# Second feed-forward of a macaron block: its first rows prepared inside attention's last two tiles

## The chip, the cores and the metric

One core of a Trainium2 chip (trn2) runs the whole program. The metric is the device time in microseconds, the median of three runs: 2588.49 us (2587.66 to 2588.99). Engines: TensorE (PE in the rows, PEld for its weight loads), VectorE (DVE), ScalarE (ACT), GpSimd (POOL) and SyncE (SP), which issues all DMAs.

## The reference

A macaron block on x of 4 x 2048 rows of 256 numbers: half a feed-forward, sparse attention, half a feed-forward.

```python
x = x + 0.5 * ffn(layernorm(x), Wr, W1, b1, W2, b2)
x = x + attn(layernorm(x), w_qkv, b_qkv, w_o, b_o, w_iq, b_iq, w_ik, b_ik, w_iw, b_iw)
x = x + 0.5 * ffn(layernorm(x), Wr, W1, b1, W2, b2)

def ffn(x, ...):        # the last of 8 experts, weighted with its router probability
    probs = softmax(x @ Wr.T)
    h = gelu(x @ W1[7] + b1[7])
    return (h @ W2[7] + b2[7]) * probs[:, 7:8]

def attn(x, ...):       # 4 index heads pick 64 keys for each query
    index_scores = einsum('bhqk,bqh->bqk', relu(einsum('bqhd,bkd->bhqk', iq, ik)), iw)
    top_idx = top_k(index_scores, 64)
    return softmax(Q @ K.T * scale, over top_idx alone) @ V @ w_o.T + b_o
```

## The kernel before

All matmuls are made of three products of a high and a low part in fp32r ("three"), so each operand is split: ScalarE or VectorE writes the high part, VectorE subtracts it for the low part.

Three phases follow each other, each a block of its own with one instruction list per engine. At the end of a block every engine drains, and all wait for each other. The first (ffn_project_phase) does the first feed-forward and attention's projections. The second (attention_phase) goes over 64 row tiles of 128 queries. The third (ffn_phase, phase "c") goes over 16 groups of 512 rows (GR), four row tiles each.

**Attention** is a pipeline over three row tiles. In tile(i) TensorE makes the index scores of row tile i + 1 (score_unit, eight units of a head and half of the keys), the logits of i - 1 and i - 2, and the transposes and value products of i - 2. ScalarE makes the relus of the scores, the sign that marks what is left out (left_out), a flag that says whether the selection has to be redone (check_result, tile redo), the exponentials and the high parts of the probabilities (high, pTh). VectorE picks the best 64 scores (MAX8 and MATCH_REPLACE8), masks the logits a quarter at a time (mask: quarters 0 and 1 after it has read the flag into a register and branched on it in checked, then 2 and 3), takes the maximum (negative_maximum), makes the low parts (low, pTl) and the output rows (output, x2t). GpSimd sums the weighted scores. SyncE loads and stores; its list for a tile ends with the load of x1 for row tile i - 1 and the store of x2 for row tile i - 2. The last two entries of the pipeline, tile(NT) and tile(NT + 1) with NT = 64, have no scores left to make: they finish row tiles 62 and 63. The scores lie in one PSUM tensor of four banks, two for each parity of the unit. Behind the last store SyncE waits until all stores of x2 have landed (line 1524), and only then the block ends.

**The second feed-forward** starts with its first group: SyncE loads xa(0), xr(0) and xa(1) (rows for the normalisation, rows for the residual); VectorE takes statistics (row_stats, L1233 and L1236), GpSimd the inverse deviation (inverse_std, L1207 and L1209), VectorE normalises (L1242), TensorE transposes into tp (L1113), ScalarE and VectorE split into xTh and xTl (L1179 and L1248). Then body(g) on each engine: TensorE makes the router product (rp), eight up products (hp), the transposes of group g + 1 and the down products (yp); ScalarE the Gelu; VectorE splits the hidden rows, prepares group g + 1 in between, and adds the residual.

The order of the work is written out by hand in each engine's list; semaphores count what is done. SBUF and PSUM are given out in the order of the declarations, and freed at a phase's end.

Of the kernel before, what the change touches and what calls it, by code (L numbers as in the profile page):

```python
# [14 lines left out]
P = 128  # L15
# [11 lines left out]
GR = 512  # L27
# [23 lines left out]
class Tensors:  # L51
    pass
# [19 lines left out]
def macaron_kernel(nc, d):  # L72
# [11 lines left out]
    with ExitStack() as outer:  # L84
# [33 lines left out]
        attention_phase(nc, d, w)  # L118
        ffn_phase(nc, d, w, "c", d.x2, d.out)
# [876 lines left out]
def ffn_phase(nc, d, w, phase, src, dst):  # L996
# [3 lines left out]
    with ExitStack() as ctx:  # L1000
# [9 lines left out]
        xa = buf("xa", [P, RT, D])  # L1010
        xr = buf("xr", [P, RT, D])
        xn = buf("xn", [P, RT, D])
        xTh = buf("xTh", [P, DC, GR], FP32R)
        xTl = buf("xTl", [P, DC, GR], FP32R)
# [10 lines left out]
        st = buf("st", [P, RT, 6])  # L1025
        mv = buf("mv", [P, RT, 2])
        ve = buf("ve", [P, RT])
        rstd = buf("rstd", [P, RT])
# [3 lines left out]
        tp = bank("tp", [P, DC, GR])  # L1032
# [5 lines left out]
        xa_loaded = count("xa_loaded")  # L1038
        xr_loaded = count("xr_loaded")
        stats = count("stats")  # L1040
        rstd_set = count("rstd_set")
        xn_set = count("xn_set")
        xT_done = count("xT_done")
        xTh_set = count("xTh_set")
        xTl_set = count("xTl_set")
# [20 lines left out]
        @block.sync  # L1066
        def _(sp):
            def at(v):

                return v if isinstance(v, int) else sp.snap(v)  # L1070

            def load_xa(g):
                row = at(g * GR)
                if not isinstance(g, int) or g > 0:
                    sp.wait_ge(xn_set, at(g * RT))
                sp.dma_start(xa[:], row_tiles(src, row)).then_inc(xa_loaded, 16)

            def load_xr(g):
                row = at(g * GR)
                if not isinstance(g, int) or g > 0:  # L1080
                    sp.wait_ge(xo_set, at(g * RT))
                sp.dma_start(xr[:], row_tiles(src, row)).then_inc(xr_loaded, 16)

            def store_xo(g):
                row = at(g * GR)
                sp.wait_ge(xo_set, at((g + 1) * RT))
                sp.dma_start(row_tiles(dst, row), xo[:]).then_inc(xo_stored, 16)

            def body(g, more=2):
                if more > 1:  # L1090
                    load_xa(g + 2)
                if more > 0:
                    load_xr(g + 1)
                store_xo(g)

            load_xa(0)
            load_xr(0)
            load_xa(1)
            body(0)
            body(1)  # L1100
            with sp.Fori(2, NG - 2) as g:
                body(g)
            body(NG - 2, more=1)
            body(NG - 1, more=0)
            sp.wait_ge(xo_stored, NG * 16)

        @block.tensor
        def _(pe):
# [58 lines left out]
            transposes(0, xn, xn_set, tp, xT_done)  # L1167
# [7 lines left out]
        def _(act):  # L1175
# [20 lines left out]
            split_high(0, tp, xT_done, xTh, xTh_set)  # L1196
# [7 lines left out]
        def _(pool):  # L1204
# [7 lines left out]
            inverse_std(0, stats, mv, ve, rstd, rstd_set)  # L1212
# [6 lines left out]
        def _(dve):  # L1219
# [95 lines left out]
def attention_phase(nc, d, w):  # L1315
# [13 lines left out]
    with ExitStack() as ctx:  # L1329
# [41 lines left out]
        zp = bank("zp", [P, 2, HALF])  # L1371
# [9 lines left out]
        x2_stored = count("x2_stored")  # L1381
# [23 lines left out]
        const_set = count("const_set")  # L1405
        block = ctx.enter_context(nc.Block())

        @block.sync
        def _(sp):
# [66 lines left out]

            def tile(i, b, j, parity, started=2, more=2, first=False, last=False):
# [46 lines left out]
            sp.wait_ge(x2_stored, NT * 16)  # L1524

        @block.tensor
        def _(pe):
# [7 lines left out]
            def score_unit(i, n):  # L1535
# [8 lines left out]
                for k in range(2):  # L1544
                    keys = slice(half * HALF + k * KN, half * HALF + (k + 1) * KN)
                    for part in range(2):
                        ins = pe.matmul(zp[:, n % 2, k * KN:(k + 1) * KN], iq[:, part, head, :], ik[:, keys],  # L1547
                                        start=(part == 0), stop=(part == 1))
# [37 lines left out]
            def check(i):  # L1586
# [6 lines left out]
                pe.matmul(pt[0:1, 0:1], cnt[:, 1:2], heavy[:], start=False, stop=True).then_inc(check_done, 1)  # L1593

# [52 lines left out]
            tile(NT, 0)  # L1647
            tile(NT + 1, 1)

        @block.scalar  # L1650
        def _(act):
            def relu(i, n):
# [8 lines left out]
                act.activation(relus[:, head, keys], zp[:, n % 2, :], ACT.Relu).then_inc(relu_set, 1)  # L1661
# [83 lines left out]
            tile(NT, 0)  # L1745
            tile(NT + 1, 1)

        @block.gpsimd
        def _(pool):
# [36 lines left out]
            with pool.Fori(1, NT // 2) as pair:  # L1786
                weigh(2 * pair, 0)
                weigh(2 * pair + 1, 1)

        @block.vector  # L1790
        def _(dve):
# [122 lines left out]

            def tile(i, parity):
# [119 lines left out]
```

## Time and profile before

| | |
|---|---|
| median of three runs | 2588.49 us |
| the profiled execution | 2589.12 us |
| its span, first to last instruction | 2587.3 us |
| mean granted clock of TensorE | 0.987 |
| busy: PE, PEld | 2416.6 (93%), 2028.0 (78%) |
| busy: DVE, ACT, POOL | 1999.3 (77%), 1731.8 (67%), 1398.5 (54%) |
| first feed-forward and projections | about 0 to 707.7 |
| attention | about 707.7 to 2161.9 |
| second feed-forward | about 2161.9 to 2587.3 |

The busy shares are those of the whole span. The page also cuts the span in 40 slices, with the busy tenths of each engine and the clock that TensorE was granted; the boundary between attention and the second feed-forward lies in the slice from 2134 to 2199, the 34th, the only one behind the 12th in which the clock is below 9 tenths. Times below are counted from the start of the span. A row of a timeline or a chain has the start and the length in microseconds, then the engine, the line, the operation and the tiles, and in brackets how long the engine was idle ahead of it and what ended that. Line numbers are those of the kernel before.

### The profile page before, as it was taken

What the parts mean: (1) busy time and instruction counts of PE and PEld (TensorE: products, weight loads), DVE (VectorE), ACT (ScalarE), POOL (GpSimd) and SP (SyncE); (2) the same over time, 40 slices, a digit from 0 to 9 for tenths busy, and PEclk for the clock granted to TensorE, in tenths of its full rate; (3) what the DMA queues carried; (4) which work ended last, traced back from release to release, by engine and by line L of the source; (5) the groups of instructions that cost most, each with busy time, mean ns of one, the idle gap of its engine ahead of it and who ended that gap; (6) DMA issues with size and microseconds to landing.
All of it is one profiled execution on the core that took longest, in us unless ns stands there. A gap on an engine that the chain in (4) does not pass through costs nothing. (4 is left out here: it accounts for less than half of the span.)

```text
span 2587.3 us, 51829 instructions
## 1 busy us (share of the span) xinstructions
PE 2416.6 (93%) x14316; PEld 2028.0 (78%) x14316; DVE 1999.3 (77%) x8829; ACT 1731.8 (67%) x2267; POOL 1398.5 (54%) x914
## 2 busy tenths in 40 slices
PE   7999999999579999999999999999999987999999
PEld 5887878788457787888887878888777876888888
DVE  6777787777458888888888888888888884666665
ACT  5454554545278888888888888888888863334343
POOL 3223323232478888888888888888888850000000
PEclk9999999999889999999999999999999998999999
DMA  4347465665941111341112511114311111212121
GB/s 124 92 145 195 122 182 147 166 159 150 241 156 50 45 49 49 103 140 45 45 44 64 178 49 49 49 49 129 114 49 48 45 33 39 66 57 65 57 67 47
DMA packets 222991, 239.52 MB, mean 93 GB/s; under 512 B 34784, under 2 KB 167904, under 8 KB 222944
## 3 DMA queue, kind: packets, MB, share of 16 engines
q1 hardware_dynamic: 222944, 238.96, 32.9%
q8 instruction: 21, 0.34, 0.1%
q14 instruction: 26, 0.21, 0.0%
HBM read 142.30 MB, written 96.60 MB: 92 GB/s over the span
## 5 line engine op out<-in xcount | busy, mean ns | idle before, releaser
L1547 PE MATMUL zp<-ik,iq 128*128 128x512 f32 x2048 | 568.3, 405 | 93.8 <-DMA iq<-iq_scratch 66.5
L1661 ACT ACTIVATE relus<-zp 128x1024 f32<-128x1024 f32 x512 | 514.3, 1019 | 66.1 <-PE zp L1547 64.1
L1547 PEld LDWEIGHTS zp<-ik,iq 128*128 128x128 f32 x2048 | 360.9, 190 | 182.1 <-issue 83.4
L1819 DVE MAX8 cand<-sc 128x8 f32<-128x32 f32 x4096 | 401.7, 187 | 0.1
L1779 POOL TENSOR_TENSOR u<-u,relus 128x1024 f32<-128x1024 f32 x127 | 306.1, 2410 | 18.2
L1774 POOL TENSOR_TENSOR u<-u,relus 128x1024 f32<-128x1024 f32 x127 | 305.5, 2405 | 18.2
L1771 POOL TENSOR_TENSOR u<-u,tie 128x1024 f32<-128x1024 f32 x127 | 304.6, 2398 | 10.6
L1668 ACT ACTIVATE relus<-relus,iw 128x1024 f32<-128x1024 f32 x256 | 295.4, 1154 | 12.2
L1531 PE MATMUL op<-v,pTh 128*128 128x256 f32 x1024 | 300.4, 293 | 0.1
L1533 PE MATMUL op<-v,pTh 128*128 128x256 f32 x1024 | 287.7, 281 | 0.0
L1532 PE MATMUL op<-v,pTl 128*128 128x256 f32 x1024 | 287.5, 281 | 0.0
L1803 DVE TENSOR_TENSOR pTl<-pt,pTh 128x512 fp32r<-128x512 f32 x256 | 175.8, 687 | 132.0 <-ACT pTh L1675 131.8
L1207 POOL TENSOR_TENSOR vec<-mvc,epsilon 128x4 f32<-128x4 f32 x16 | 4.5, 284 | 400.3 <-DVE mvc L1236 400.3
L1531 PE MATMUL lp<-kT,qT 128*128 128x512 f32 x512 | 209.7, 410 | 0.9 <-DVE mx L1879 0.8
L1533 PE MATMUL lp<-kT,qT 128*128 128x512 f32 x512 | 202.1, 395 | 0.0
L1767 POOL TENSOR_TENSOR gate<-ones 128x1 f32<-128x1 f32 x127 | 84.7, 667 | 216.5 <-DVE sc L1811 206.3
L1532 PE MATMUL lp<-kT,qT 128*128 128x512 f32 x512 | 201.7, 394 | 0.0
L1531 PEld LDWEIGHTS op<-v,pTh 128*128 128x128 f32 x1024 | 193.7, 189 | 7.9 <-issue 0.3
L1532 PEld LDWEIGHTS op<-v,pTl 128*128 128x128 f32 x1024 | 194.1, 190 | 5.0
L1675 ACT ACTIVATE pTh<-pt 128x512 fp32r<-128x512 f32 x256 | 153.4, 599 | 63.4 <-PE pt L1558 58.1
L1533 PEld LDWEIGHTS op<-v,pTh 128*128 128x128 f32 x1024 | 193.4, 189 | 0.0
L746 POOL TENSOR_TENSOR iqla<-iqfa,iqha 128x512 fp32r<-128x512 f32 x32 | 40.9, 1296 | 251.1 <-DVE xTla L831 243.0
(212 smaller groups left out, 6576.8 us busy)
## 6 DMA issues: line engine op xcount, KB each, us to landing
iq<-iq_scratch SPq DMA_DIRECT2D x128, 256.0 KB, 3.8
qT<-qT_scratch SPq DMA_DIRECT2D x64, 256.0 KB, 2.7
kT<-kT_scratch SPq DMA_DIRECT2D x64, 256.0 KB, 4.0
v<-v_scratch SPq DMA_DIRECT2D x32, 512.0 KB, 5.9
xaa<-in_x SPq DMA_DIRECT2D x16, 512.0 KB, 3.5
xra<-in_x SPq DMA_DIRECT2D x16, 512.0 KB, 6.3
csa<-in_cs_t SPq DMA_DIRECT2D x16, 512.0 KB, 6.2
x_scratch<-xoa SPq DMA_DIRECT2D x16, 512.0 KB, 5.5
```

What stands on the lines that cost most here:

```text
L1531: pe.matmul(to, lh, rh, start=start, stop=False)
L1532: pe.matmul(to, ll, rh, start=False, stop=False)
L1533: return pe.matmul(to, lh, rl, start=False, stop=stop)
L1547: ins = pe.matmul(zp[:, n % 2, k * KN:(k + 1) * KN], iq[:, part, head, :], ik[:, keys], start=(part == 0), stop=(part == 1))
L1661: act.activation(relus[:, head, keys], zp[:, n % 2, :], ACT.Relu).then_inc(relu_set, 1)
L1668: act.activation(relus[:, head, keys], relus[:, head, keys], ACT.Copy, scale=iw[:, parity, head:head + 1]).then_inc(weighted, 1)
L1675: act.activation(pTh[:, c % 2, :], pt[:], ACT.Copy).then_inc(pth_set, 1)
L1771: pool.tensor_tensor(u[:, keys], u[:, keys], tie[:], ALU.add).then_inc(pool_step, 1)
L1774: pool.tensor_tensor(u[:, keys], u[:, keys], relus[:, 2, keys], ALU.add).then_inc(pool_step, 1)
L1779: pool.tensor_tensor(u[:, keys], u[:, keys], relus[:, 1, keys], ALU.add).then_inc(u_set, 1)
L1803: dve.tensor_tensor(pTl[:, c % 2, :], pt[:], f32(pTh[:, c % 2, :]), ALU.subtract).then_inc(ptl_set, 1)
L1819: n = step(dve.max(ranks[:, g, :], quads[:, g // (BLOCK // GRP), g % (BLOCK // GRP), :, :]))
```

## The change

The preparation of group 0 of the second feed-forward leaves that phase and goes into attention's last two tiles. Rows 0 to 511 of x2 have been stored by then for a long time.

- SyncE: in the list of row tile 63, in front of the load of x1 for row tile 62, load_first_rows: it waits for four stores of x2 and for the last score unit, then loads 512 rows into xa.
- VectorE: in tile(NT), between low(62, 3) and the reading of the flag for row tile 63, first_rows: statistics, a wait for GpSimd, four normalised row tiles. After the negated maximum of row tile 63, first_low: the two low parts.
- GpSimd: behind its loop, the two operations of the inverse deviation.
- TensorE: between tile(NT) and tile(NT + 1), first_transposes: eight transposes. ScalarE: at the same place, first_high: two copies.
- Buffers that both phases use are declared around both: xn and four small tiles are new there (4,256 bytes a partition, ahead of attention's own buffers), xa lies in the index queries iq, xTh and xTl in the index keys ik. The scores' even bank pair is now tp, which both phases share; the odd pair is a tensor of its own.
- Seven semaphores and x2_stored live across both phases.
- The wait for all stores of x2 leaves attention. In the next phase SyncE loads xa(1) first, then waits for the stores, then loads xr(0).

```diff
@@ macaron_kernel
-        attention_phase(nc, d, w)
-        ffn_phase(nc, d, w, "c", d.x2, d.out)
+        with ExitStack() as rest:
+            w.xn = sb(rest, nc, "xn_turned", [P, RT, D])
...
+            w.tp = psum(rest, nc, "tp_shared", [P, DC, GR])
+            w.xa = f32(w.iq[:].rearrange("p a h q -> p (a h q)")).rearrange("p (r d) -> p r d", r=RT)
+            w.xTh, w.xTl = (w.ik[:, part * DC * GR:(part + 1) * DC * GR].rearrange("p (c n) -> p c n", c=DC)
+                            for part in range(2))
...
+            w.x2_stored = sem(rest, nc, "att_x2_stored")
+            attention_phase(nc, d, w)
+            ffn_phase(nc, d, w, "c", d.x2, d.out)
@@ ffn_phase, sync
-            load_xa(0)
+            load_xa(1)
+            sp.wait_ge(w.x2_stored, NT * 16)
             load_xr(0)
-            load_xa(1)
             body(0)
@@ ffn_phase, tensor, scalar, gpsimd, vector
-            transposes(0, xn, xn_set, tp, xT_done)
-            split_high(0, tp, xT_done, xTh, xTh_set)
-            inverse_std(0, stats, mv, ve, rstd, rstd_set)
-            dve.wait_ge(xa_loaded, 16)
-            row_stats(0, xa, st, mv, stats)
-            normalise(0, xa, mv, rstd, rstd_set, stats, xn, xn_set)
-            split_low(0, tp, xTh, xTh_set, xTl, xTl_set)
-            clear_steps()
@@ attention_phase
-        zp = bank("zp", [P, 2, HALF])
+        zp = [w.tp[:].rearrange("p c n -> p (c n)"), bank("zp_odd", [P, HALF])[:]]
@@ sync
+            def load_first_rows():
+                sp.wait_ge(x2_stored, RT * 16)
+                sp.wait_ge(z_done, NT * NU)
+                sp.dma_start(w.xa, d.x2[0:GR, :].rearrange("(r p) d -> p r d", p=P)).then_inc(xa_loaded, 16)
...
+                if j == TB - 1 and last:
+                    load_first_rows()
                 if started > 0:
                     load_x1(i - 1)
...
             store_x2(NT - 1)
-            sp.wait_ge(x2_stored, NT * 16)
@@ tensor
+            def first_transposes():
+                pe.wait_ge(relu_set, NT * NU)
+                for r in range(RT):
+                    pe.wait_ge(xn_set, r + 1)
+                    for c in range(DC):
+                        ins = pe.transpose(w.tp[:, c, r * P:(r + 1) * P], w.xn[:, r, c * P:(c + 1) * P], w.ident[:])
+                        if r == RT - 1:
+                            ins.then_inc(xT_done, 1)
...
             tile(NT, 0)
+            first_transposes()
             tile(NT + 1, 1)
@@ scalar
+            def first_high():
+                for c in range(DC):
+                    act.wait_ge(xT_done, c + 1)
+                    act.activation(w.xTh[:, c, :], w.tp[:, c, :], ACT.Copy).then_inc(xTh_set, 1)
...
             tile(NT, 0)
+            first_high()
             tile(NT + 1, 1)
@@ gpsimd, behind the loop
+            pool.wait_ge(stats, RT)
+            pool.tensor_tensor(w.ve[:], w.mv[:, :, 1], w.epsilon[:], ALU.add).then_inc(pool_step, 1)
+            pool.wait_ge(pool_step, 1)
+            pool.tensor_tensor(w.rstd[:], w.ve[:], w.mhalf[:], ALU.pow).then_inc(rstd_set, 1)
+            pool.sem_clear(pool_step)
@@ vector
+            def first_rows():
+                dve.wait_ge(xa_loaded, 16)
+                last = [step(dve.bn_stats(w.st[:, r, :], w.xa[:, r, :])) for r in range(RT)]
+                for r in range(RT):
+                    dve.wait_ge(dve_step, last[r])
+                    dve.bn_aggr(w.mv[:, r, :], w.st[:, r, :]).then_inc(stats, 1)
+                dve.wait_ge(rstd_set, 1)
+                dve.wait_ge(stats, RT)
+                for r in range(RT):
+                    dve.tensor_scalar(w.xn[:, r, :], w.xa[:, r, :], w.mv[:, r, 0:1], w.rstd[:, r:r + 1],
+                                      ALU.subtract, ALU.mult).then_inc(xn_set, 1)
+
+            def first_low():
+                for c in range(DC):
+                    dve.wait_ge(xTh_set, c + 1)
+                    dve.tensor_tensor(w.xTl[:, c, :], w.tp[:, c, :], f32(w.xTh[:, c, :]),
+                                      ALU.subtract).then_inc(xTl_set, 1)
...
                 if live(i):
                     groups = group_best(mine, range(24, 48))
+                if isinstance(i, int) and i == NT:
+                    first_rows()
                 if live(i - 1):
                     checked(i - 1, sc[:, 1 - parity, :])
...
                     negative_maximum(i - 1)
+                if isinstance(i, int) and i == NT:
+                    first_low()
```

## Rows read from the trace of the kernel before

**Rows 1.** Chain that ended last, merged pieces: start us, length us, what.

```profile
2161.92 3.86 DMA xac<-x_scratch
2165.80 1.41 DVE stc L1233 x4
...
2173.14 0.60 PE rpc L1120
...
2187.96 1.10 PE tpc L1113 x8
```

**Rows 2.** SyncE's timeline, stores of x2 for row tiles 60 and 63: start us, length us, what.

```profile
2111.61 0.43 SPq L1475 DMA_DIRECT2D x_scratch<-x2t  x1
...
2159.81 0.34 SPq L1475 DMA_DIRECT2D x_scratch<-x2t  x1
```

**Rows 3.** Instructions of line 1329, the phase boundary: engine, count, ns, start us.

```profile
L1329 SPq COMPARE_BRANCH  x1: 38/38/38, 2161.5 to 2161.5; - x1
...
L1329 PEldq EVENT_SEMAPHORE  x1: 51/51/51, 2161.9 to 2161.9; - x1
```

**Rows 4.** VectorE's timeline at attention's end and the next phase's start: start, length, idle before.

```profile
2118.90 2.34 DVE L1819 MAX8 cand<-sc 128x8 f32<-128x32 f32 x24
2121.62 0.06 DVE L1878 MEMSET dve_gate<- 1x1 f32 x1 [0.38 <-issue]
...
2136.25 0.69 DVE L1803 TENSOR_TENSOR pTl<-pt,pTh 128x512 fp32r<-128x512 f32 x1 [1.38 <-ACT pTh L1675]
2140.22 0.06 DVE L1878 MEMSET dve_gate<- 1x1 f32 x1 [3.27 <-ACT redo L1698]
...
2143.59 0.69 DVE L1879 CUSTOM_DVE_ANT_0 pr<-lp,left 128x512 f32<-128x512 f32 x1 [2.00 <-issue]
...
2168.90 1.38 DVE L1242 TENSOR_SCALAR xnc<-xac,mvc,rstdc 128x256 f32<-128x256 f32 x4 [1.42 <-POOL rstdc L1209]
```

**Rows 5.** ScalarE's timeline in the same stretch.

```profile
2120.15 0.25 ACT L1698 ACTIVATE redo<-pt,due 1x1 int32<-1x1 f32 x1 [0.38 <-PE pt L1593]
...
2138.88 0.25 ACT L1698 ACTIVATE redo<-pt,due 1x1 int32<-1x1 f32 x1 [0.38 <-PE pt L1593]
2145.89 2.00 ACT L1679 ACTIVATE pr<-pr,nm 128x2048 f32<-128x2048 f32 x1 [6.76 <-DVE nm L1885]
...
2172.27 1.28 ACT L1182 ACT_TABLE_LOAD   x1
```

**Rows 6.** TensorE's timeline in the same stretch.

```profile
2119.88 0.19 PE L1592 MATMUL pt<-ones,cnt 128*1 128x1 f32 x2 [1.59 <-ACT left L1687]
...
2138.60 0.19 PE L1592 MATMUL pt<-ones,cnt 128*1 128x1 f32 x2 [1.59 <-ACT left L1687]
...
2141.12 0.77 PE L1531 MATMUL lp<-kT,qT 128*128 128x512 f32 x1
...
2144.54 0.39 PE L1533 MATMUL lp<-kT,qT 128*128 128x512 f32 x1
...
2158.93 0.28 PE L1533 MATMUL op<-v,pTh 128*128 128x256 f32 x1
```

**Rows 7.** Four stretches: us, busy (count) of PE, PEld, DVE, ACT, POOL, PEclk, DMA, GB/s.

```profile
2113.00:2121.00 8.00, 5.25 (x44) 4.83 (x45) 8.00 (x53) 3.73 (x7) 0.00 (x0) 1.00 0.02 8
2139.00:2140.00 1.00, 1.00 (x8) 1.00 (x8) 0.00 (x0) 0.13 (x1) 0.00 (x0) 0.72 0.00 0
2142.00:2143.00 1.00, 1.00 (x4) 0.76 (x4) 0.00 (x0) 0.00 (x0) 0.00 (x0) 0.58 0.00 0
2173.00:2177.00 4.00, 3.86 (x10) 2.00 (x11) 0.08 (x1) 1.34 (x3) 0.00 (x0) 0.50 0.13 45
```

**Rows 8.** Timeline at the boundary in front of attention, GpSimd's first operation.

```profile
707.75 0.10 POOL L1750 MEMSET ones<- 128x1 f32 x1 [10.33 <-POOLq L129]
```

**Rows 9.** Instructions of line 129, the same boundary.

```profile
L129 PEldq EVENT_SEMAPHORE  x1: 51/51/51, 707.7 to 707.7; - x1
```

**Rows 10.** Score matmuls of attention, line 1547: count, ns, first and last start.

```profile
L1547 PE MATMUL zp<-ik,iq x2048: 387/393/796, 710.1 to 2102.4; 128*128 128x512 f32 x187
```

More of the change, by code:

```diff
@@ L51, with __init__ @@
 class Tensors:
-    pass
+    def __init__(self):
+        self.signals = {}
 def sb(ctx, nc, name, shape, dt=FP32):
@@ L117, in macaron_kernel @@
             ffn_project_phase(nc, d, w)
-        attention_phase(nc, d, w)
-        ffn_phase(nc, d, w, "c", d.x2, d.out)
+        with ExitStack() as rest:
+            w.xn = sb(rest, nc, "xn_turned", [P, RT, D])
+            w.st = sb(rest, nc, "st_first", [P, RT, 6])
+            w.mv = sb(rest, nc, "mv_first", [P, RT, 2])
+            w.ve = sb(rest, nc, "ve_first", [P, RT])
+            w.rstd = sb(rest, nc, "rstd_first", [P, RT])
+            w.tp = psum(rest, nc, "tp_shared", [P, DC, GR])
+            w.xa = f32(w.iq[:].rearrange("p a h q -> p (a h q)")).rearrange("p (r d) -> p r d", r=RT)
+            w.xTh, w.xTl = (w.ik[:, part * DC * GR:(part + 1) * DC * GR].rearrange("p (c n) -> p c n", c=DC)
+                            for part in range(2))
+            for name in ("xa_loaded", "stats", "rstd_set", "xn_set", "xT_done", "xTh_set", "xTl_set"):
+                w.signals[name] = sem(rest, nc, name + "_c")
+            w.x2_stored = sem(rest, nc, "att_x2_stored")
+            attention_phase(nc, d, w)
+            ffn_phase(nc, d, w, "c", d.x2, d.out)
 def ffn_project_phase(nc, d, w):
@@ L1008, in count @@
             return sem(ctx, nc, name + "_" + phase)
-        xa = buf("xa", [P, RT, D])
+        xa, xn, xTh, xTl = w.xa, w.xn, w.xTh, w.xTl
+        st, mv, ve, rstd, tp = w.st, w.mv, w.ve, w.rstd, w.tp
         xr = buf("xr", [P, RT, D])
-        xn = buf("xn", [P, RT, D])
-        xTh = buf("xTh", [P, DC, GR], FP32R)
-        xTl = buf("xTl", [P, DC, GR], FP32R)
         hf = buf("hf", [P, 2, GR])
@@ L1024, in ffn_phase @@
         pr = buf("pr", [P, RT])
[L1025 to L1028, printed above, removed]
         table = buf("table", [P, 1])
@@ L1031, in ffn_phase @@
         xo = buf("xo", [P, RT, D])
-        tp = bank("tp", [P, DC, GR])
         hp = bank("hp", [P, 2, GR])
@@ L1036, in ffn_phase @@
         rt = bank("rt", [P, RT, E])
-        xa_loaded = count("xa_loaded")
+        xa_loaded = w.signals["xa_loaded"]
         xr_loaded = count("xr_loaded")
[L1040 to L1045, printed above, removed]
+        stats = w.signals["stats"]
+        rstd_set = w.signals["rstd_set"]
+        xn_set = w.signals["xn_set"]
+        xT_done = w.signals["xT_done"]
+        xTh_set = w.signals["xTh_set"]
+        xTl_set = w.signals["xTl_set"]
         router_done = count("router_done")
@@ L1380, in attention_phase @@
         x1_loaded = count("x1_loaded")
-        x2_stored = count("x2_stored")
+        x2_stored = w.x2_stored
         z_done = count("z_done")
@@ L1405, in attention_phase @@
         const_set = count("const_set")
+        xa_loaded, stats, rstd_set = w.signals["xa_loaded"], w.signals["stats"], w.signals["rstd_set"]
+        xn_set, xT_done = w.signals["xn_set"], w.signals["xT_done"]
+        xTh_set, xTl_set = w.signals["xTh_set"], w.signals["xTl_set"]
         block = ctx.enter_context(nc.Block())
@@ L1546, in score_unit @@
                     for part in range(2):
-                        ins = pe.matmul(zp[:, n % 2, k * KN:(k + 1) * KN], iq[:, part, head, :], ik[:, keys],
+                        ins = pe.matmul(zp[n % 2][:, k * KN:(k + 1) * KN], iq[:, part, head, :], ik[:, keys],
                                         start=(part == 0), stop=(part == 1))
@@ L1660, in relu @@
                         act.wait_ge(s_set, (i - 1) * 2 + half + 1)
-                act.activation(relus[:, head, keys], zp[:, n % 2, :], ACT.Relu).then_inc(relu_set, 1)
+                act.activation(relus[:, head, keys], zp[n % 2], ACT.Relu).then_inc(relu_set, 1)
             def weight(i, head, half, parity):
```

## Prediction, before the run

> **What bounds the kernel now.** First the chain that ended last, in order of time: it runs backwards from the end through the second feed-forward on TensorE with no gap, and then leaves TensorE at one place, between attention's last output and the first matmul of the next phase [rows 1]. The load of the first 512 rows is issued at 2161.92 and lands 3.86 us later; statistics, the inverse deviation on GpSimd, the normalised rows, eight transposes and the two splits follow, and the router's first matmul starts at 2173.14. For all that time TensorE has no matmul of the feed-forward. Second, SyncE's own row and the rows of the phase boundary [rows 2, 3]: the last store of x2 is issued at 2159.81 and takes 0.34 us of SyncE, until 2160.15; SyncE's branch is at 2161.5, after the wait for the store to land, and the engines are let go at 2161.9. Third, the timelines of VectorE, ScalarE and TensorE over attention's last two tiles [rows 4 to 6]: tile 64 of the pipeline (it finishes row tile 62) and tile 65 (it finishes row tile 63, the last) have no scores to make, so every engine waits for the next in turn. Whatever goes into a wait that ends anyway is free there, and whatever makes one end later moves the end of attention one for one.
>
> **Taken away.** Between the end of SyncE's last store issue and TensorE's first matmul lie now 2173.14 - 2160.15 = 12.99 us. What stays of it after the change is the boundary itself, 2161.9 - 2161.5 = 0.4 us [rows 3], and the first instruction behind it: at the boundary in front of attention GpSimd's first operation began at 707.75, where the engines were let go at 707.7 [rows 8, 9]; I take 0.1. So 12.99 - 0.5 = **12.5 us off the path**: 1.35 of waiting for the store (2160.15 to 2161.5), the rest the load and its processing. The wait for the store now stands on SyncE ahead of the load of the first residual rows alone; behind it on SyncE are that load and the loads and stores of later groups. The residual rows are wanted when the first down products are done, later than the transposes that follow the group's up matmuls, and these came at 2187.96, 14.8 us after the router [rows 1]; nobody waits. The load of group 1 stands ahead of that wait, is issued about 0.1 us after the boundary and needs 3.86 us like the first one; VectorE wants it after the second hidden split, that is after 18 matmuls (3.5 us at full clock, taking half of what ten took at 0.50 [rows 7]), a Gelu and two steps of its own; TensorE wants what comes of it only 14.8 us in. Hidden. The ScalarE table load for Gelu used to run under the last split; it now begins at the boundary and takes 1.28 [rows 5], while the router's six matmuls take 1.2 to 2.3. Hidden, or a few tenths late at a place where TensorE has two banks to fill before it waits.
>
> **Added, SyncE.** One load, in the list of row tile 63 ahead of the x1 load of tile 62. Its two waits (four x2 stores, all 512 score units) are true when SyncE gets there, right after a store that it issues at 2111.61 [rows 2]: the last score matmul started at 2102.4 [rows 10]. The x1 load behind it waits for the next output, a whole tile later, so 0.4 us of issue costs nothing. With 3.86 us to land the rows are there at 2116, 20 us before VectorE reads them.
>
> **Added, VectorE, first_rows.** It stands after low(62, 3), which ends at 2136.25 + 0.69 = 2136.94, in a gap of 3.27 us until mask(63, 0) at 2140.22 [rows 4]. Its length is that of the same work in the next phase: from the first statistics at 2165.80 to the end of the four normalised rows at 2168.90 + 1.38 = 2170.28, so 4.48 us with GpSimd's step in the middle [rows 1, 4]. It ends at 2141.42, 1.20 after the mask began before. Is the test of the redo flag (a load into a register and a branch) added to that? ScalarE wrote the flag until 2138.88 + 0.25 = 2139.13 and the mask followed 1.09 later. One tile earlier the flag was there at 2120.40 and the mask began at 2121.62, also 1.22 later, though MAX8 work ran until 2118.90 + 2.34 = 2121.24 [rows 4, 5]: the test runs beside queued work of VectorE. The four normalisations begin at 2136.94 + 3.10 = 2140.04, so 1.1 to 1.2 of test ends before 2141.42. I take **mask(63, 0) 1.2 us later**; 2.3 if the test comes after them.
>
> **Added, TensorE, first_transposes.** The logits of quarter 2 began at 2141.12 [rows 6], right behind values(62, 3). The eight transposes now come between: 1.10 us at full clock [rows 1], by halving the clock 2.2. The last two need the last normalised row (2141.42), so the logits start at 2142.3 to 2143.3. They also need mask(63, 0), which ends at 2142.2, so the two delays lie beside each other and don't add. VectorE sat idle 2.00 us before mask 2 waiting for these logits [rows 4], so TensorE sets the pace here. The twelve logits took 2141.12 to 2144.93 [rows 6], nearly half of it at half clock. By the row of ten matmuls in 3.86 us at clock 0.50 [rows 7] twelve take 4.6 at half and 2.3 at full clock. Bounds for the end of the logits: 2142.3 + 2.3 + 0.2, no later than now, and 2143.3 + 4.6 + 0.2 = 2148.1, **3.2 later**. I take **1.2**, the shift of the start with the same mixture of clocks, as the granted clock was low from 2139 to 2142.8 (0.72 and 0.58 in the slices that hold its fall and its rise) [rows 7] and TensorE has no less to do there than before. Everything after it, the exponential (2145.89 [rows 5]), four rounds of transpose, split and values, and the output, is one chain and shifts with it.
>
> **Added at no cost.** first_high on ScalarE: two activations of 512 columns, about 1.1 us in all as an estimate from 2.00 for 2,048 columns, between the flag (2139.13) and the exponential (2145.89) [rows 5]. first_low on VectorE: two subtractions of the shape of low, 2 x 0.69 = 1.4 us [rows 4], after the negated maximum; the exponential that starts there lasts 2.00 us on ScalarE and VectorE has nothing to do until it is over. Without these covers they would cost 1.1 and 1.4. GpSimd has no work left in this stretch; its two operations are inside the 4.48. The score bank's even half, the index queries and keys are reused, not moved; the score matmuls and relu read the same shapes.
>
> **The clock.** The first ten matmuls of the feed-forward ran at 0.50 of the clock, that is 1.2 GHz, after 10 us of idleness and eight short transposes [rows 7]: 3.86 us that would be 1.9 at 2.4 GHz. Now TensorE's pause shrinks to 2160.6 - (2158.93 + 0.28) = 1.4 us [rows 6]. Two pauses of 1.59 us in this stretch stand for what follows: after that of 2119.88 the clock stayed at full, after that of 2138.60 it fell at once (0.72 in 2139 to 2140) [rows 6, 7]. So between nothing and **1.9 us** is gained; I take the middle, 0.9.
>
> **Sum** against the profiled execution: -12.5 + 1.2 - 0.9 = -12.2; 2587.3 of span becomes 2575.1, its time 2589.12 becomes 2576.9. The median of the runs shown is 0.6 below that execution: **2576.3**.
>
> **Rivals.** (1) *The last tile gives more back.* The transposes stand between values and logits at half clock and the clock is not raised until the logits are over: +3.2 instead of +1.2, and the feed-forward still starts at half clock: -12.5 + 3.2 = -9.3, 2579.2. For it: TensorE is idler in 2137 to 2143 than anything else here. Against it: from 2139 to 2142.3 it is busy as before. 0.2.
> (2) *TensorE starts late behind the boundary.* Before, its first instruction of the phase waited 7 us for data, which hid any cost of getting at new code; GpSimd's row at the earlier boundary shows 0.05 us, TensorE's own is not in the trace [rows 8, 9]. If its instructions had to be brought first, that would be a transfer; the quickest one here, the last store, took 2159.81 to 2161.5, 1.7 us [rows 2, 3], so -12.2 + 1.7 = -10.5, 2578.0. 0.08. The Trainium skill ("Runtime: NRT & Kernel Launch", section Instruction fetch mechanics) says that a taken branch to a target outside the pages already held forces a transfer before execution goes on; by that rule this rival holds, and no row before tells whether TensorE's target is held.
> (3) *Slower: attention's loop pays for the new layout.* Five small tiles (4,256 bytes a partition) now lie ahead of attention's buffers, so kT, v, relus, sc and all else move. The change breaks even when each of the 64 row tiles gets 12.2 / 64 = 0.19 us longer. VectorE makes 64 MAX8 a tile at 2.34 / 24 = 0.098 each [rows 4]; 5 ns more on each is 0.32 a tile, +20.5 in all, 2597. For it: VectorE is busy nearly all of a tile. Against it: nothing in the trace ties a duration to a place, and the shapes are the same. 0.04.
> (4) *It doesn't do what it says*: the first rows are ready late, or something else holds group 0, such as the second group's load. Then the wait moves into the first group, gaining only the 1.35 us of the store plus a little, 2587. The margins above (20 us and 2 us) are against it. 0.03.
>
> **How the numbers follow.** Forecast 0.65 (2574 to 2578), rivals 0.2, 0.08, 0.04, 0.03. The range: at the low end nothing given back and the whole clock gained, 12.5 + 1.9 = 14.4, less 0.5 for the spread of runs: 2573.6. At the high end 12.5 - 3.2 - 1.7 = 7.6 off: 2580.9. What a measurement can tell from no change is 0.2%, 5.2 us, so faster means under 2583.3: forecast and rivals 1 and 2, 0.93; same 0.03; slower 0.04.
>
> **What would show it.** In the profile after: no wait on the load in front of the router; SyncE's last store and the router's first matmul 0.6 us apart (rival 2: 2 us or more); mask(63, 0) 4.5 us after low(62, 3) instead of 3.3, and the last output 1.2 later against the one of row tile 61 (rival 1: 3); granted clock of the first matmuls above 0.5; the distance between attention's first and last output but two as before (rival 3: 20 us more). The forecast is wrong if the distance of store and matmul stays above 3 us or if the period of the loops moves.

## Result and profile after

The changed kernel takes 2571.68 us (median of 4 runs, 2570.64 to 2572.34) against 2588.07 of the kernel before (2585.69 to 2588.99). The ratio is 0.9937, with a 95% interval of 0.9924 to 0.9949: 16.4 us less, where 12.2 were forecast, and 1.9 us under the low end of the range. Measured again in 5 runs beside other kernels, it was 0.9948 (0.9934 to 0.9961) of the kernel before, 15.0 us less. The two intervals overlap: the change is faster by some 15 to 16 us.

The chain of the changed kernel, start and length in us. The first row answers to the router's first matmul in rows 1; the transposes of the later groups mark the period of the second feed-forward.

```profile
2161.87 0.40 PE rpc L1127
...
2175.18 0.90 PE tp_shared L1120 x8
...
2200.51 0.91 PE tp_shared L1120 x8
...
2225.85 0.91 PE tp_shared L1120 x8
...
2276.55 0.91 PE tp_shared L1120 x8
...
2301.46 0.91 PE tp_shared L1120 x8
```

No load, no statistics and no split stand in front of the router any more [rows 1], and its first matmul comes 11.3 us earlier. But there is more in these rows: the groups follow each other after 25.34 us (2200.51 to 2225.85), one of them after 24.91 (2276.55 to 2301.46). The kernel before, in the same view, has 25.50:

```profile
2213.49 1.07 PE tpc L1113 x8
...
2238.99 1.07 PE tpc L1113 x8
```

The boundary after, SyncE's timeline, with the last store of x2 and the load of group 1 [rows 2]:

```profile
2161.08 0.34 SPq L1477 DMA_DIRECT2D x_scratch<-x2t  x1
2161.82 0.39 SPq L1083 DMA_DIRECT2D iq<-x_scratch  x1
```

and the instructions of the boundary's line, 1328 now [rows 3]:

```profile
L1328 SPq DRAIN  x1: 124/124/124, 2161.5 to 2161.5; - x1
...
L1328 PEldq EVENT_SEMAPHORE  x1: 51/51/51, 2161.8 to 2161.8; - x1
```

The store's issue ends at 2161.42 and the router starts at 2161.87, 0.45 us later: 0.5 was forecast.

VectorE's timeline in attention's last two tiles [rows 4]:

```profile
2136.72 0.69 DVE L1832 TENSOR_TENSOR pTl<-pt,pTh 128x512 fp32r<-128x512 f32 x1 [1.38 <-ACT pTh L1693]
2137.33 1.40 DVE L1946 BATCH_NORM_STATS2 st_first<-iq 128x6 f32<-128x256 f32 x4
...
2140.41 1.38 DVE L1953 TENSOR_SCALAR xn_turned<-iq,mv_first,rstd_first 128x256 f32<-128x256 f32 x4 [1.41 <-POOL rstd_first L1816]
...
2141.74 0.06 DVE L1907 MEMSET dve_gate<- 1x1 f32 x1
...
2146.34 0.16 DVE L1914 TENSOR_REDUCE nm<-mx 128x1 f32<-128x4 f32 x1
2146.41 1.28 DVE L1959 TENSOR_TENSOR ik<-tp_shared,ik 128x512 fp32r<-128x512 f32 x2
...
2160.57 0.48 DVE L1927 SCALAR_TENSOR_TENSOR x2t<-op,rinv_t,x1t 128x256 f32<-128x256 f32 x1 [1.83 <-PE op L1541]
```

low(62, 3) to mask(63, 0) is 2141.74 - 2136.72 = 5.02 us instead of 3.97: 1.05 later, and the test of the flag is not added to the normalised rows. TensorE's timeline over the same time [rows 6]:

```profile
2140.97 1.32 PE L1608 MATMUL tp_shared<-ident,xn_turned 128*128 128x128 f32 x8
2142.56 0.47 PE L1539 MATMUL lp<-kT,qT 128*128 128x512 f32 x1 [0.27 <-DVE mx L1908]
```

and the granted clock (the number behind the busy times) in four stretches [rows 7]:

```profile
2139.00:2141.00 2.00, 1.87 (x17) 1.69 (x17) 0.59 (x3) 0.25 (x1) 1.22 (x2) 1.00 0.00 0
...
2147.00:2149.00 2.00, 0.32 (x2) 0.32 (x3) 0.76 (x3) 1.63 (x2) 0.00 (x0) 0.69 0.00 0
...
2151.00:2155.00 4.00, 3.79 (x21) 3.79 (x21) 1.24 (x3) 0.60 (x1) 0.00 (x0) 0.55 0.21 66
...
2161.00:2165.00 4.00, 3.13 (x14) 2.07 (x15) 0.05 (x1) 2.20 (x4) 0.00 (x0) 1.00 0.55 154
```

The clock does not fall at 2139 this time, falls before 2149 and stays at half until about 2154.6 (0.55 over 2151 to 2155), and is at its full 2.4 GHz when the feed-forward starts.

**Where the 16.8 us of span (2587.3 to 2570.5) are**, each a distance within one trace:

| stretch | before | after | difference |
|---|---|---|---|
| start to the output of row tile 61 | 2130.65 | 2131.12 | +0.47 |
| output of 61 to output of 63 | 28.65 | 29.45 | +0.80 |
| output of 63 to the router's first matmul | 13.84 | 1.30 | -12.54 |
| that matmul to the same of group 1 | 27.26 | 25.36 | -1.90 |
| from there to the end | 386.90 | 383.27 | -3.63 |

The last row is the one that no term of the forecast had. The first is the spread between executions: attention started 2.8 us earlier in this trace (704.99 against 707.75) and took 3.2 longer from there to that output (1426.1 against 1422.9); in a second trace of the changed kernel it took 1421.0.

### The profile page after: what moved, and what is told of

Read it like the earlier page. It is cut to its first block and busy times, and to the rows that moved or that the text cites. A ratio compares the mean times of both kernels' runs of the same rounds, so it can differ in the third digit from the quotient of the medians.

```text
span 2570.5 us, 51829 instructions
## 1 busy us (share of the span) xinstructions
PE 2408.9 (94%) x14316; PEld 2022.8 (79%) x14316; DVE 1997.8 (78%) x8829; ACT 1730.4 (67%) x2267; POOL 1395.3 (54%) x914
## 5 line engine op out<-in xcount | busy, mean ns | idle before, releaser
L1555 PE MATMUL tp_shared<-ik,iq 128*128 128x512 f32 x1024 | 293.3, 408 | 91.9 <-DMA iq<-iq_scratch 68.7
L1795 POOL TENSOR_TENSOR u<-u,tie 128x1024 f32<-128x1024 f32 x127 | 304.2, 2395 | 10.6
L1679 ACT ACTIVATE relus<-tp_shared 128x1024 f32<-128x1024 f32 x256 | 261.5, 1022 | 63.9 <-PE tp_shared L1555 63.8
L1686 ACT ACTIVATE relus<-relus,iw 128x1024 f32<-128x1024 f32 x256 | 295.3, 1154 | 12.2
L1555 PEld LDWEIGHTS tp_shared<-ik,iq 128*128 128x128 f32 x1024 | 179.8, 190 | 148.2 <-issue 85.6
L1555 PE MATMUL zp_odd<-ik,iq 128*128 128x512 f32 x1024 | 286.4, 401 | 4.6 <-ACT relus L1679 4.6
L1679 ACT ACTIVATE relus<-zp_odd 128x1024 f32<-128x1024 f32 x256 | 260.1, 1016 | 4.5 <-PE zp_odd L1555 2.4
L1555 PEld LDWEIGHTS zp_odd<-ik,iq 128*128 128x128 f32 x1024 | 180.2, 190 | 35.9 <-ACT relus L1679 7.7
L1539 PEld LDWEIGHTS op<-v,pTh 128*128 128x128 f32 x1024 | 193.2, 189 | 7.8 <-issue 0.3
```

Of the source, the lines that this page charges most:

```text
L1539: pe.matmul(to, lh, rh, start=start, stop=False)
L1555: ins = pe.matmul(zp[n % 2][:, k * KN:(k + 1) * KN], iq[:, part, head, :], ik[:, keys], start=(part == 0), stop=(part == 1))
L1679: act.activation(relus[:, head, keys], zp[n % 2], ACT.Relu).then_inc(relu_set, 1)
L1686: act.activation(relus[:, head, keys], relus[:, head, keys], ACT.Copy, scale=iw[:, parity, head:head + 1]).then_inc(weighted, 1)
L1795: pool.tensor_tensor(u[:, keys], u[:, keys], tie[:], ALU.add).then_inc(pool_step, 1)
```

## Experiments

Whole times of one kernel scatter by up to 8.8 us from run to run, in part in phases that nobody touched (over all profiles attention starts at 703.2 to 707.8), so beside the ratios the distances of the table above are read in each trace. They stand together here, in us; the last column is the mean step from one down matmul to the next in ns. "Router" is the router's first matmul; group 0 is the distance from it to the same matmul of group 1. Each row is one trace.

| kernel | 61 to 63 | 63 to router | group 0 | other groups | router to end | down step |
|---|---|---|---|---|---|---|
| before | 28.65 | 13.84 | 27.26 | 25.51 | 414.16 | 119.9 |
| after | 29.45 | 1.30 | 25.36 | 25.34, 3 of 24.92 | 408.63 | 117.8, 113.4 |
| after_again | 30.34 | 1.30 | 25.34 | 25.34, 2 of 24.92 | 409.05 | 117.8, 113.3 |
| keep_store_wait | 29.53 | 2.67 | 26.89 | 25.34, 4 of 24.92 | 409.69 | 117.8, 113.3 |
| layout_only | 28.89 | 13.89 | 27.10 | 25.34, 4 of 24.91 | 409.92 | 117.8, 113.3 |
| hidden_old_place | 30.27 | 1.29 | 25.55 | 25.55 | 413.28 | 119.9 |
| after_pad64 | 30.41 | 1.30 | 25.54 | 25.55 | 413.31 | 119.9 |
| before_pad64 | 28.71 | 13.84 | 26.64 | 24.90, 4 of 25.30 | 406.39 | 113.4, 117.8 |
| later_turning | 28.95 | 1.30 | 25.34 | 25.33 | 409.83 | 117.8 |
| later_low | 28.62 | 1.30 | 25.34 | 25.34 | 409.96 | 117.8 |
| busy_pause | 26.94 | 1.30 | 25.35 | 25.35 | 409.93 | 117.8 |
| busy_pause_far | 26.92 | 1.30 | 24.93 | 24.93, 3 of 25.35 | 405.00 | 113.4, 117.8 |

**The step of the down matmuls.** The 96 down matmuls (128x256) of a group follow each other more closely in the changed kernel. TensorE's timeline of the kernel before, the second and the last down matmul of the group that ends before 2226:

```profile
2214.52 0.28 PE L1121 MATMUL ypc<-w2h,hlc 128*128 128x256 f32 x1
...
2225.79 0.28 PE L1122 MATMUL ypc<-w2l,hhc 128*128 128x256 f32 x1
```

and the same two of two groups of the changed kernel:

```profile
2201.38 0.28 PE L1128 MATMUL ypc<-w2h,hlc 128*128 128x256 f32 x1
...
2212.45 0.28 PE L1129 MATMUL ypc<-w2l,hhc 128*128 128x256 f32 x1
...
2277.41 0.28 PE L1128 MATMUL ypc<-w2h,hlc 128*128 128x256 f32 x1
...
2288.07 0.28 PE L1129 MATMUL ypc<-w2l,hhc 128*128 128x256 f32 x1
```

94 steps in 11.27, 11.07 and 10.66 us: 119.9, 117.8 and 113.4 ns. The duration of one matmul (0.28) is the same in all; only the distance of their starts shows it. Times 96, the second is 0.2 us a group less than the first and the third 0.6. Two theories: the place of the buffers (A), or the moved work and the other moment of the start (B).

The rest of a group changed too, by amounts that nearly cancel. The first of the 30 up matmuls behind the router's small transposes, and the group's eight transposes, in the kernel before:

```profile
2206.34 0.50 PE L1120 MATMUL hpc<-xThc,w1h 128*128 128x512 f32 x1
...
2213.33 1.23 PE L1113 MATMUL tpc<-ident,xnc 128*128 128x128 f32 x8
```

and in the changed kernel:

```profile
2193.26 0.49 PE L1127 MATMUL hpc<-ik,w1h 128*128 128x512 f32 x1
...
2200.35 1.07 PE L1120 MATMUL tp_shared<-ident,xn_turned 128*128 128x128 f32 x8
```

The 30 take 6.99 us before and 7.09 after; with the 18 others of a group the up matmuls lose 0.2 us, and the transposes win back 0.17. In all ten kernels whose xTh and xTl lie in the index keys the 30 take 7.10, in before and before_pad64 6.98. So place tells there as well, but no experiment was made for it.

**layout_only**: the buffers as in the changed kernel, the work as before. Parts of its difference from the changed kernel; GpSimd's and VectorE's share goes back in the same way.

```diff
+            load_xa(0)
+            load_xr(0)
             load_xa(1)
-            sp.wait_ge(w.x2_stored, NT * 16)
-            load_xr(0)
...
+            transposes(0, xn, xn_set, tp, xT_done)
...
+            split_high(0, tp, xT_done, xTh, xTh_set)
...
-                if j == TB - 1 and last:
-                    load_first_rows()
...
+            sp.wait_ge(x2_stored, NT * 16)
...
-            first_transposes()
...
-            first_high()
```

> The kernel before with the buffers of the changed kernel and nothing moved: group 0 is prepared behind the boundary, the stores are waited for at attention's end. In the changed kernel the groups of the second feed-forward take 25.34 us instead of 25.51 and its down matmuls follow each other every 117.8 or 113.4 ns instead of 119.9. Theory A, the place of the buffers sets that pace: the groups take 25.3 here too, and the time is 3 to 4 us under the kernel before, 2584 to 2585. Theory B, it comes from the moved work (another start of the phase against clock and code): the groups take 25.51 as before and the time is that of the kernel before within 1 us.

2584.03 us against 2587.27, ratio 0.9990 (0.9980 to 0.9999). Its chain:

```profile
2188.03 0.90 PE tp_shared L1120 x8
...
2213.36 0.91 PE tp_shared L1120 x8
```

25.33, and router to end 409.92 against 414.16. Theory A: 4.2 us of the second feed-forward come from the place of the buffers alone. The whole time is 3.2 us less (3 to 4 were expected), by an interval that just excludes no change.

**hidden_old_place**: the changed kernel, with hf and all that follows at the addresses of before (hh at 87,936 bytes in the partition, 75,840 in the changed kernel).

```diff
         xr = buf("xr", [P, RT, D])
+        pad = buf("pad", [P, 3024])
         hf = buf("hf", [P, 2, GR])
```

> The changed kernel with a pad of 12,096 bytes between xr and hf, so that hf, hh, hl and all that follow lie in the second feed-forward at the addresses of the kernel before. Theory A in its narrow form (the place of hh and hl, the weights of the down matmuls, sets the pace): the down matmuls come every 119.9 ns again, the groups take 25.5, the time is 3 us above the changed kernel's, 2574.5 to 2575. Theory B, or a place of other buffers (xn, xTh, xTl): 25.34 and 2571.7.

2574.56 against 2587.27, ratio 0.9949 (0.9933 to 0.9966). Its chain:

```profile
2173.10 0.91 PE tp_shared L1121 x8
...
2198.66 0.90 PE tp_shared L1121 x8
```

25.56, with steps of 119.9 ns in every group. So the down matmuls' step hangs on hf, hh, hl or what follows, not on xn, xTh or xTl. And this kernel is the change without what its layout did to the down matmuls: 12.7 us less than the kernel before, by the interval 8.8 to 17.3.

**before_pad64 and after_pad64**: one pad of 64 bytes at the same place in each kernel.

```diff
+        pad = buf("pad", [P, 16])
         hf = buf("hf", [P, 2, GR])
```

> The kernel before with one thing: a pad of 64 bytes ahead of hf in the second feed-forward, so that hf, hh, hl and what follows lie 64 bytes further (hh at 88,000 instead of 87,936: an odd multiple of 64 instead of an even one, as in the changed kernel, where it lies at 75,840). Theory A1, the pace of the down matmuls hangs on that odd or even multiple of 64 bytes: their steps are 117.8 or 113.4 ns instead of 119.9, the groups take 25.3 instead of 25.5, the end of the phase comes about 3.5 us earlier. Theory A2, it hangs on the coarse place (some 12 KB lower or higher): 119.9 and 25.5, the time of the kernel before.

> The changed kernel with the same pad of 64 bytes ahead of hf (hh at 75,904, an even multiple of 64). Theory A1: steps of 119.9 ns and groups of 25.5 us. Theory A2: 117.8 or 113.4 and 25.34, as in the changed kernel.

before_pad64 takes 2577.51 against 2585.38, ratio 0.9969 (0.9959 to 0.9979): 7.9 us for 64 bytes. Its chain:

```profile
2186.53 1.08 PE tpc L1114 x8
...
2211.42 1.08 PE tpc L1114 x8
```

24.89. after_pad64 (one run, 2573.84) has the opposite:

```profile
2172.07 0.91 PE tp_shared L1121 x8
...
2197.63 0.90 PE tp_shared L1121 x8
```

25.56. Theory A1, that an odd or even multiple of 64 bytes decides, holds in these four kernels (before, changed, and each with the pad), and in the eight others as well: hh at an even multiple of 64 bytes (87,936 and 75,904) gives 119.9 ns in all 16 groups, at an odd one (75,840 and 88,000) 117.8 or 113.4 in all 16. The size was missed for before_pad64: 7.8 us of the phase and not 3.5, because eleven of the 16 groups there had steps of 113.4 to 113.6.

**keep_store_wait**: the wait for the stores put back at attention's end.

```diff
             store_x2(NT - 1)
+            sp.wait_ge(x2_stored, NT * 16)
```

> The changed kernel with one thing undone: SyncE waits at attention's end until all stores of x2 have landed. By the theory that this wait was 1.35 us of the path (from the end of the last issue to SyncE's branch), the router's first matmul comes 1.3 to 1.4 us later against the last output, and the time is 1.3 us above the changed kernel's, about 2573.0. A pause of TensorE that is longer by as much may bring the half clock back at the start of the feed-forward: then up to 1.9 more. The groups of the second feed-forward keep the period of the changed kernel, 25.34 us. If the store's landing was hidden anyway, the time stays at 2571.7.

2576.66 against 2587.27, ratio 0.9958 (0.9942 to 0.9975), so 10.6 less than the kernel before instead of 15 to 16; 2573.0 was expected. Three of its four runs took 2576.6 to 2576.7 and the profiled one 2568.2, so the trace explains the distances below and not the median. SyncE's timeline:

```profile
2154.55 0.34 SPq L1477 DMA_DIRECT2D x_scratch<-x2t  x1
2156.66 0.39 SPq L1083 DMA_DIRECT2D iq<-x_scratch  x1
```

Issue to issue is 2.11 us instead of 0.74: the wait was 1.37. The pause of TensorE grows to 2.76, and 1.3 us into the feed-forward, which starts at 2156.71, the clock falls:

```profile
2156.00:2158.00 2.00, 1.29 (x6) 0.60 (x7) 0.00 (x0) 1.31 (x2) 0.00 (x0) 1.00 0.05 13
2158.00:2160.00 2.00, 2.00 (x7) 1.51 (x6) 0.00 (x0) 0.76 (x2) 0.00 (x0) 0.50 0.81 253
```

Group 0 takes 26.89, 1.55 more than the 25.34 of most others. In this one trace the wait and the half clock together cost 2.9 us.

**later_turning, later_low, busy_pause**: what the added work costs, and what the clock does. Parts of the three differences:

```diff
# later_turning, in the tiles of VectorE, TensorE and ScalarE
+                if isinstance(i, int) and i == NT:
+                    first_stats()
                 if live(i - 2):
                     low(i - 2, 3)
...
-            first_transposes()
             tile(NT + 1, 1)
...
+                if isinstance(i, int) and i == NT + 1:
+                    first_transposes()
                 if live(i - 2):
                     transposes(i - 2, 0)
...
+                if isinstance(i, int) and i == NT + 1:
+                    first_high()
                 if live(i - 2):
                     high(i - 2, 0)
...
+                if isinstance(i, int) and i == NT:
+                    first_low()
                 if live(i - 1):
                     low(i - 1, 0)
# later_low: first_low() stands behind output(i - 2, inverse)
# busy_pause: later_low, and in first_transposes
+                pe.wait_ge(xn_set, RT)
+                for again in range(2):
+                    for r in range(RT):
+                        for c in range(DC):
+                            pe.transpose(w.tp[:, c, r * P:(r + 1) * P], w.xn[:, r, c * P:(c + 1) * P], w.ident[:])
```

> The changed kernel with the added work put into wider gaps: the statistics between low(62, 2) and low(62, 3), the normalised rows behind low(62, 3), the eight transposes on TensorE between the last logits and the first transposes of row tile 63, where it waits 3.1 us for the exponential, the high parts behind that exponential, the low parts in front of low(63, 0). By the theory that the added work made the last tile 0.8 us longer because it stood in front of mask(63, 0) and of the logits, that goes: output of row tile 63 is 0.8 us earlier against that of row tile 61 (28.65 instead of 29.45), time 2570.9. With TensorE busier in the pause the clock may stay up there: up to 1 us more. Rival: the transposes delay those of row tile 63 instead, and nothing is won.

> later_turning with first_low moved behind the output of row tile 62, where VectorE waits 1.45 us for ScalarE: low(63, 0) is then no longer behind it (it came 4.13 us after the negated maximum, 3.66 in the kernel before). Expected: 3.7 again, and the last output 0.4 us earlier, if the clock falls at the same places. If TensorE's half clock, and not VectorE, sets the last tile's length, the last output doesn't move.

> later_low with the eight transposes of group 0 made three times in a row (the first two times for nothing, into the same place), so that TensorE works through most of its wait for the last exponential. It leaves no part of the result out. Theory: the half clock in the last row tile (0.50 from 2143 to 2149.6 in later_turning) comes from that idle stretch; with it filled the clock stays at 1.0 and the distance from the negated maximum to the last output shrinks from 14.7 to about 13.0 us, below the 13.6 of the kernel before; time 1 to 1.5 us under later_low. Rival: the clock falls all the same, or the extra transposes push those of row tile 63 back: no gain or 1 us lost.

Against the kernel before they measured 0.9930 (0.9913 to 0.9948), 0.9935 (0.9919 to 0.9950) and 0.9931 (0.9916 to 0.9946): 18.7, 17.7 and 18.9 us less, by times that the intervals don't tell apart (medians 2568.59, where 2570.9 was expected, 2567.69 and 2566.48). The distances do. In later_turning the mask and the logits are early (output of 61 to negated maximum 14.26 us, 15.22 in the changed kernel), but half of that is lost behind it: 28.95 from 61 to 63, 0.5 less than in the changed kernel's trace where 0.8 was expected. The clock is at half there; the stretches of later_turning, and then those of busy_pause at the same place of the tile:

```profile
2143.00:2145.00 2.00, 1.12 (x4) 0.72 (x4) 1.38 (x3) 1.64 (x4) 0.00 (x0) 0.53 0.00 0
2145.00:2147.00 2.00, 1.35 (x7) 1.35 (x8) 0.99 (x2) 0.20 (x1) 0.00 (x0) 0.50 0.03 3
2147.00:2149.00 2.00, 2.00 (x11) 2.00 (x11) 0.69 (x1) 0.40 (x1) 0.00 (x0) 0.50 0.45 129
```

```profile
2141.00:2143.00 2.00, 0.66 (x4) 0.42 (x4) 0.25 (x1) 1.72 (x5) 0.00 (x0) 1.00 0.00 0
2143.00:2145.00 2.00, 1.50 (x13) 1.50 (x14) 2.00 (x5) 0.60 (x1) 0.00 (x0) 1.00 0.08 22
2145.00:2147.00 2.00, 1.93 (x18) 1.72 (x16) 0.63 (x2) 0.60 (x1) 0.00 (x0) 1.00 0.37 117
```

From the negated maximum to the last output later_turning takes 14.69 us, later_low 13.64 and busy_pause 12.69. In busy_pause sixteen more transposes that nobody needs keep TensorE busy in its wait for the exponential; 12.7 is 0.9 less than the 13.60 to 13.69 of the three kernels that had nothing added there, and busy_pause_far repeats it (12.70). That they push the others back, the rival, falls: the transposes of row tile 63 start 2.35 us after the negated maximum, 2.34 in the kernel before.

The whole distance from 61 to 63 is 26.94, 1.7 us under the 28.65 of the kernel before, but the other 0.8 lies in front of the negated maximum, where the added transposes had not run yet. There later_low, with the same work so far, has a half clock and busy_pause has none (later_low first, some 9 to 12 us behind the output of row tile 61):

```profile
2135.00:2138.00 3.00, 3.00 (x12) 2.74 (x12) 1.37 (x6) 0.00 (x0) 0.00 (x0) 0.50 0.01 3
```

```profile
2133.00:2137.00 4.00, 3.33 (x20) 2.85 (x21) 1.84 (x10) 0.22 (x1) 0.00 (x0) 1.00 0.01 2
```

In later_low low(63, 0) comes 3.77 us after the negated maximum instead of 4.13, the 0.4 expected, but this doesn't show that first_low stood in its way. The changed kernel, whose first_low ends long before, has 4.12 where the clock is at half in this place (trace of after) and 3.66 where it is full (after_again). In later_turning the high part and first_low were done at the same moment (2144.88 and 2144.87), so either would have held low(63, 0) back.

**busy_pause_far and after_again**: busy_pause with 12,160 bytes ahead of hf, which puts hh at 88,000, and the changed kernel beside it.

```diff
         xr = buf("xr", [P, RT, D])
+        pad = buf("pad", [P, 3040])
         hf = buf("hf", [P, 2, GR])
```

> The changed kernel, unaltered, beside the next one and the kernel before on one chip. Expected: 2571 to 2573, 0.9937 of the kernel before; the distance from the output of row tile 61 to that of 63 between 29 and 30 us by where the half clock falls; groups of the second feed-forward at 25.34, some at 24.92; first group at full clock (25.3, not 26.9).

> busy_pause with a pad of 12,160 bytes ahead of hf: hh at 88,000, the place that it has in before_pad64 (an odd multiple of 64, 12 KB further up), where 10 of 16 groups had down matmuls every 113.4 ns and not 117.8. Theory: the coarse place decides between 113.4 and 117.8, the odd multiple between these and 119.9. Then most groups take 24.9 and the second feed-forward 406.4 - 1.7 = 404.7 us instead of 409.9; the time is 4 to 5 us under busy_pause, 2562. Rival: the share of 113.4 hangs on something else (where xTh, xTl or xn lie, or the moment): 25.34 and 2566.5.

Side by side: before 2583.74, after_again 2568.74, ratio 0.9948 (0.9934 to 0.9961), 2.3 us under the expected 2571 and with 30.34 us from 61 to 63 where 29 to 30 was expected; busy_pause_far 2562.12, ratio 0.9918 (0.9904 to 0.9932). The chain of the latter:

```profile
2192.70 0.91 PE tp_shared L1121 x8
...
2217.64 0.92 PE tp_shared L1121 x8
```

24.94, in 12 of the 15 distances; 405.00 from router to end, 404.7 were expected. So the coarse place sets which of 117.8 and 113.4 is the commoner (none of busy_pause's 16 groups had 113.4, twelve of these have), though not which group gets which, and this kernel is the fastest of the study: 21.6 us under the kernel before, 6.6 under the change.

## Why the prediction missed, point by point

- **Taken away, 12.5**: measured 12.54 from the output of row tile 63 to the router, and 0.45 us from store to matmul where 0.5 was put. Right, and the wait for the stores by itself is 1.37 (1.35 forecast), shown by keep_store_wait. Rival 2, TensorE late behind the boundary, is out: the router starts with the load of group 1, 0.05 us apart. The Trainium skill ("Runtime: NRT & Kernel Launch", Instruction fetch mechanics) says that a taken branch to a page outside the two held waits for a fetch. No such wait shows at this boundary, with 0.45 us from the store's end to the matmul; whether TensorE's target was held, no trace tells.
- **The last tile, +1.2**: five traces with the change's own placing have 29.45, 29.53, 30.27, 30.34 and 30.41, three with nothing added 28.65, 28.71 and 28.89. Means 30.0 and 28.75: +1.25. The number is right as a mean, and partly by luck. The mask came 1.05 later, with the test of the flag beside the queued work, as argued. But the shift did not run down the chain as one piece with "the same mixture of clocks". Output of 61 to negated maximum is 15.05 to 15.20 without the added work and 15.80 to 15.98 in four of the five with it, 0.74 more in the mean; the fifth, after, had no half clock there and 15.22, where later_turning, without it too, has 14.26. The rest lies behind the negated maximum and follows the clock: with some 3 us of half clock there it takes 13.55 to 13.69, with or without the change (keep_store_wait has 13.55), with some 7 us 14.23 to 14.69. Work in the wider gaps (later_low, 28.62) costs nothing.
- **The clock, -0.9**: mis-sized. The middle of two bounds was taken where the outcome is one or the other. After a pause of 1.4 us the first group ran at full clock in all eight traces that have that pause (24.93 to 25.55 us, each by its layout), in the one with 2.76 it did not. Of the 1.90 of group 0, 0.17 is the layout and 1.73 the clock, near the bound of 1.9.
- **The step that failed** is the one that isn't in the sum. The forecast took the other fifteen groups as unchanged, and rival 3, the only place that spoke of the new layout, looked at attention alone, for a loss, and dismissed it with "nothing in the trace ties a duration to a place". Attention's loop indeed didn't move: its start to the output of row tile 61 is 1422.9 before, 1426.1 after, 1421.0 in after_again, 1423.6 in layout_only. The second feed-forward did, by 3.6 us, and "the period of the loops moves" was one of the forecast's own signs of being wrong. The change moved hf, hh, hl and what follows by 12,096 bytes, from an even to an odd multiple of 64, and the 96 down matmuls of each group, which have hh and hl as weights, start every 117.8 or 113.4 ns instead of 119.9. Without that (hidden_old_place) the whole change is worth 12.7 us, against 12.2 forecast. That these two agree is luck in part: in its trace the last tile costs 1.6 and not 1.2, and group 0 gives 1.7 and not 0.9.
- **The rest**: the load of group 1, the residual rows and the Gelu table cost nothing, as said; the first group takes no longer than the others (25.36 and 25.34).

## What to carry to other kernels

When a change adds, drops or reorders buffers, ask of every dense loop of TensorE that reads them whether their address changes, and compare the distance between matmul starts, not their durations. A pad of 64 bytes on the kernel before was worth 7.9 us here, half of what the change was: try one as the control. At a phase boundary, prepare the next phase's first operands in waits of the last tile, and try work for TensorE in its longest wait: in two traces here it was free there, and the clock stayed up.

## What the runs showed of the hardware

- The step between fp32r matmuls of 256 columns with 128x128 weights took three values, 119.9, 117.8 and 113.4 ns as the mean of a group. Which of them depends on the address of hf, hh (a weights' buffer), hl and what lies behind them; told by that of hh, never 119.9 at an odd multiple of 64 bytes, always at an even one, and mostly 113.4 at 88,000 and mostly 117.8 at 75,840. The streamed w2h and w2l lie at even multiples (32,896 and 41,088) by the declarations and weren't moved. Whether the parity matters alone or against theirs, which of hf, hh, hl and the buffers behind them it is, and what makes single groups switch, wasn't tried and stays open.
- The step of the fp32r up matmuls (512 columns) moved too: 30 of them took 6.98 us in before and before_pad64 and 7.10 in the ten kernels whose streamed operand lies elsewhere. Not tried by itself.
- Between the outputs of row tiles 61 and 63 TensorE's clock was at half twice in eight traces, from about 9 and from about 19 us behind the first, and once, from 16.6 us on, in after and later_turning, with nearly the same work in front; one us or two of a run's time hang on it. In the two traces in which useless transposes fill the 3.1 us wait for an exponential it stayed at 1.00, but in front of that wait as well, so they show that the fill goes with a full clock and not how much of it the fill brings.
- VectorE's register load and branch on a flag run beside four queued normalisations: the gate's write starts at 2141.74, and the four end at 2141.79 (2140.41 + 1.38).
